# A decoder layer: the last chunk's attention output by halves, chunk 0's values in pass 0, gates behind the cross outputs

### What is the reference?

```python
x = x + attn(layernorm(x))     # 16 heads of 16, causal in blocks of 64 tokens, W_qkv, W_out, biases
x = x + xattn(layernorm(x), ctx, ctx, ...)
x = x + ffn(layernorm(x))      # relu MLP plus top-2 routing weights times one expert product

def xattn(x, k, v, Wh, wg_w, wo_w, gn_gamma, gn_beta):     # two heads of 128
    Q, K, V = x @ Wh, k @ Wh, v @ Wh                       # per head
    scores = einsum('bshe,bthe->bhst', Q, K) / sqrt(128)
    A = maximum(abs((scores * decay).sum(axis=0)), 1.0)    # summed over the batch of 16
    O = einsum('hst,bthe->bshe', A, V)
    Y = groupnorm(O) * gn_gamma + gn_beta
    return (relu(x @ wg_w) * Y) @ wo_w
```

### What does the change do?

At the start the load of chunk 0's context and of the cross weights no longer stand ahead of x's second chunk; the constants come in one load, and the context of chunks 0 to 2 in one. Five dummy products (`stay_awake`) stand on TensorE where chunk 0's values stood, and these are computed in pass 0. At the end the last chunk's attention output goes by halves (one sequence each) through transpose, eviction, projection, residual and statistics; the gate of chunk 2 moves behind its attention, those of chunks 3 to 7 move later, and the gates of chunks 4 to 7 now stand between the cross outputs.

```diff
@block.sync
             load_wqkv(1, ld_wk)
             load_wqkv(0, ld_wq)
-            sp.dma_start(const_sb[:, 3 * D:4 * D], const_in[:, 3 * D:4 * D]).then_inc(ld_wh, 16)
-            sp.dma_start(v_all[:, 0, :, :], ctx_in[0]).then_inc(ld_ctx0, 16)
+            load_wqkv(2, ld_wv)
             sp.dma_start(tiles(x_all[:, 1, :]), x_dram[:, 1]).then_inc(ld_x1, 16)
-            load_wqkv(2, ld_wv)
-            sp.dma_start(const_sb[:, 0:3 * D], const_in[:, 0:3 * D]).then_inc(ld_const, 16)
-            sp.dma_start(const_sb[:, 4 * D:], const_in[:, 4 * D:]).then_inc(ld_const, 16)
+            sp.dma_start(const_sb[:, :], const_in).then_inc(ld_const, 16)
...
-            sp.dma_start(v_all[:, 1:3, :, :], ctx_in.rearrange("c p k n -> p c k n")[:, 1:3]).then_inc(ld_ctx1, 16)
+            sp.dma_start(v_all[:, 0:3, :, :], ctx_in.rearrange("c p k n -> p c k n")[:, 0:3]).then_inc(ld_ctx0, 16)
...
@block.scalar, vector, tensor
                 else:
                     act.wait_ge(x1nT_ps, i)
                     copy_out(u_bank[1], x1nT_of(i - 1)[0], x1nT_hi)
-                if i == 1:
-                    early_values(2, g_bank[0])
+                if i < 2:
+                    early_values(2 * i, g_bank[0])
                 lay_mask(i, 2)
                 lay_mask(i, 3)
                 if i + 2 < NC:
...
             act.activation(mask_full[:, :], c_bank[:, :], ACT.Copy).then_inc(mask_full_sb, 1)
             act.wait_ge(mask_full_sb, 1)
             hT_out(0, g_bank[0])
-            early_values(0, o_bank)
             wqkv_part(2, ld_wv)
             act.wait_ge(ld_first, 16)
             k_out(0, g_bank[1])
...
                 for t, bank in enumerate(banks):
                     act.activation(moe[:, t, :], bank[:, 0:D], ACT.Copy,
                                    scale=rw[c % 2][:, t:t + 1]).then_inc(moe_sb, 1)
+
+            def attT_half(t, bank):
+                act.wait_ge(attT_ps, NC + t)
+                act.activation(attT[0][:, :, t * P:(t + 1) * P], halves(bank)[:, :, t * P:(t + 1) * P],
+                               ACT.Copy).then_inc(attT_hi, 1)
 
             act.wait_ge(kp_ps, 1)
             copy_out(g_bank[0], kT[:, :, :], kp_sb)
...
             exps(NC - 1, 3)
             probsT_out(NC - 1, 2)
             probsT_out(NC - 1, 3)
-            act.wait_ge(w_ps, 3)
-            gate_out(2, u_bank[0])
+            attT_half(0, g_bank[0])
             act.wait_ge(x1nT_ps, 7)
             copy_out(u_bank[2], x1nT_of(6)[0], x1nT_hi)
-            act.wait_ge(w_ps, 4)
-            gate_out(3, u_bank[3])
-            act.wait_ge(attT_ps, 8)
-            copy_out(g_bank[0], attT[0][:, :, :], attT_hi)
+            attT_half(1, u_bank[0])
+            act.wait_ge(vx_ps, 7)
+            copy_out(u_bank[3], v_all[:, 5, :, :], va_sb)
+            act.wait_ge(qp_ps, 7)
             act.wait_ge(sc_ps, 6)
             copy_out(u_bank[1], qpT[:, :, :], qp_sb)
-            act.wait_ge(w_ps, 5)
-            gate_out(4, u_bank[0])
-            act.wait_ge(vx_ps, 7)
-            copy_out(u_bank[2], v_all[:, 5, :, :], va_sb)
-            act.wait_ge(w_ps, 6)
-            gate_out(5, g_bank[1])
+            act.wait_ge(w_ps, 3)
+            gate_out(2, g_bank[0])
             act.wait_ge(x1nT_ps, 8)
-            copy_out(g_bank[0], x1nT_full, xf_sb)
+            copy_out(u_bank[2], x1nT_full, xf_sb)
             act.wait_ge(xf_sb, 1)
             act.activation(x1nT_of(7)[0], x1nT_full, ACT.Copy).then_inc(x1nT_hi, 1)
             act.wait_ge(vx_ps, 8)
             copy_out(u_bank[3], v_all[:, 6, :, :], va_sb)
-            act.wait_ge(w_ps, 7)
-            gate_out(6, u_bank[0])
+            act.wait_ge(w_ps, 4)
+            gate_out(3, u_bank[0])
+            act.wait_ge(w_ps, 5)
+            gate_out(4, g_bank[0])
             act.wait_ge(sh3, 1)
             on_out(0, o_bank)
-            act.wait_ge(w_ps, 8)
-            gate_out(7, u_bank[3])
+            act.wait_ge(w_ps, 6)
+            gate_out(5, u_bank[3])
             act.wait_ge(sh3, 2)
             on_out(1, u_bank[1])
             act.wait_ge(yT_ps, 1)
             y_out(0, 0, u_bank[2])
             y_out(0, 1, u_bank[2])
+            act.wait_ge(w_ps, 7)
+            gate_out(6, u_bank[0])
             act.wait_ge(z1_sb, 1)
             z_hi(0)
             act.wait_ge(sh3, 3)
...
             y_out(1, 1, u_bank[2])
             act.wait_ge(sh3, 4)
             on_out(3, o_bank)
+            act.wait_ge(w_ps, 8)
+            gate_out(7, u_bank[3])
             act.wait_ge(yT_ps, 3)
             y_out(2, 0, u_bank[2])
             y_out(2, 1, u_bank[2])
...
             dve.wait_ge(k_sb, 1)
             dve.wait_ge(parity_set, 1)
             dve.tensor_scalar(k_two[:, :, 0, :], kT[:, :, :], parity[:, 0:1], None, ALU.mult).then_inc(first_keys, 1)
-            dve.wait_ge(ld_const, 32)
+            dve.wait_ge(ld_const, 16)
             v_out(0, o_bank)
             hT_split(1, g_bank[1])
             for i in range(NC - 1):
...
             def values_out(c, bank):
                 dve.tensor_copy(v_all[:, c, :, :], halves(bank)).then_inc(vd_sb, 1)
 
+            def attT_lo_half(t, bank):
+                at = slice(t * P, (t + 1) * P)
+                dve.wait_ge(attT_hi, NC + t)
+                dve.tensor_tensor(attT[1][:, :, at], halves(bank)[:, :, at], attT[0][:, :, at].bitcast(F32),
+                                  ALU.subtract).then_inc(attT_lo, 1)
+
+            def add_half(t, bank):
+                xt = x_all[:, NC - 1, t * D:(t + 1) * D]
+                dve.wait_ge(y_ps, NC + t)
+                dve.wait_ge(xb_sb, TPC * NC)
+                dve.tensor_tensor(xt, bank[:, 0:D], xt, ALU.add).then_inc(x1_sb, 1)
+
+            def stats_half(t):
+                dve.wait_ge(x1_sb, NC + t)
+                dve.bn_stats(bn2[:, t, :], x_all[:, NC - 1, t * D:(t + 1) * D])
+
             soften(NC - 1, 0)
             soften(NC - 1, 1)
             soften(NC - 1, 2)
...
             norm2_stats(6)
             dve.wait_ge(vx_ps, 5)
             values_out(4, g_bank[0])
-            norm2(6)
             dve.wait_ge(vx_ps, 6)
             values_out(7, o_bank)
             dve.wait_ge(pv_ps, 15)
             att_out(NC - 1, 0, u_bank[1])
+            norm2(6)
             dve.wait_ge(pv_ps, 16)
             att_out(NC - 1, 1, g_bank[1])
+            attT_lo_half(0, g_bank[0])
             dve.wait_ge(x1nT_hi, 7)
             lo_of(u_bank[2], x1nT_of(6), x1nT_lo)
-            dve.wait_ge(attT_hi, 8)
-            lo_of(g_bank[0], attT, attT_lo)
-            add_attention(7, o_bank)
-            norm2_stats(7)
+            attT_lo_half(1, u_bank[0])
+            add_half(0, o_bank)
+            stats_half(0)
+            add_half(1, g_bank[1])
+            stats_half(1)
+            dve.drain()
+            for t in range(TPC):
+                dve.bn_aggr(mv2[:, t, :], bn2[:, t, :]).then_inc(ag2, 1)
             norm2(7)
             dve.wait_ge(x1nT_hi, 8)
             dve.tensor_tensor(x1nT_of(7)[1], x1nT_full, x1nT_of(7)[0].bitcast(F32), ALU.subtract).then_inc(x1nT_lo, 1)
...
                                           att[:, t, k * P:(k + 1) * P], ident)
                 mm.then_inc(attT_ps, 1)
 
+            def attention_half(t, bank):
+                pe.wait_ge(att_sb, TPC * (NC - 1) + t + 1)
+                for k in range(KT):
+                    mm = pe.transpose(bank[:, k * TOK + t * P:k * TOK + t * P + P], att[:, t, k * P:(k + 1) * P], ident)
+                mm.then_inc(attT_ps, 1)
+
             def cross_queries(c, bank, lo=None):
                 srcT = x1nT_of(c)
                 for gn, xn in ((0, 0), (1, 0), (0, 1)):
...
                     pe.wait_ge(w_sb, i - 1)
                 features(g_bank[0], wqkv, D, hT, k_ps, (hT_lo, i + 2))
                 if i == 0:
-                    pe.wait_ge(ld_const, 32)
+                    pe.wait_ge(ld_const, 16)
                     pe.wait_ge(mask_full_sb, 1)
                     for h in range(KT):
                         mm = pe.matmul(c_bank[:, h * P:(h + 1) * P], whT_sb[:, h, :], whT_sb[:, h, :],
...
                 if i > 0:
                     pe.wait_ge(x1_sb, i)
                 tokens(both(g_bank[1]), hT, wqkv, D, 2 * D, v_ps)
-                if i == 1:
-                    pe.wait_ge(q_sb, 3)
-                    cross_values(2, g_bank[0])
+                if i < 2:
+                    pe.wait_ge(q_sb, i + 2)
+                    if i == 0:
+                        pe.wait_ge(ld_ctx0, 16)
+                    cross_values(2 * i, g_bank[0])
                 turn_probs(i, 2)
                 turn_probs(i, 3)
                 if i + 2 < NC:
...
                 if i == 1:
                     pe.wait_ge(va_sb, 3)
                 if i == 0:
-                    pe.wait_ge(q_sb, 2)
-                    pe.wait_ge(ld_ctx1, 16)
+                    pe.wait_ge(va_sb, 1)
                     cross_values(1, g_bank[0])
                 if gated:
                     pe.wait_ge(wag_lo, 2)
```

(61 more changed lines are left out.)

### Where does the old version spend its time?

One profiled execution on the slowest core, in us unless ns is written; L12 is line 12 of the kernel. 1 busy time (PEld: TensorE's weight loads), 2 busy tenths in 40 slices (PEclk: granted clock), 3 DMA queues, 4 the chain that ended last, 5 costly groups with the idle time before them and its releaser, 6 DMA issues.

```text
span 206.9 us, 6003 instructions
## 1 busy us (share of the span) xinstructions
PE 199.8 (97%) x2412; PEld 188.3 (91%) x2412; DVE 160.2 (77%) x408; ACT 134.6 (65%) x268; POOL 84.9 (41%) x173
## 2 busy tenths in 40 slices
PE   7999999999999999999999999999899999999993
PEld 5698899999999999999998999997789999999993
DVE  1669689769779797898795886435899999998684
ACT  3656857948848948769578573354898877565520
POOL 3387855073082082274010010104689375664400
PEclk9999999999999999999999999999999999999999
DMA  6996691121121122211211200000000011030113
GB/s 180 362 373 141 227 297 40 23 59 32 24 52 29 36 48 51 47 28 41 57 30 21 59 3 0 3 0 0 0 5 0 0 54 51 0 100 7 52 54 101
DMA packets 14524, 13.89 MB, mean 67 GB/s; under 512 B 1952, under 2 KB 13088, under 8 KB 14368
## 3 DMA queue, kind: packets, MB, share of 16 engines
q1 hardware_dynamic: 14208, 13.39, 22.6%
q10 hardware_dynamic: 288, 0.12, 0.3%
HBM read 7.34 MB, written 2.10 MB: 46 GB/s over the span
## 4 chain that ended last, share of the span: by engine, by line
PE 77%; DVE 8%; ACT 6%; DMA 2%; POOL 1%; issue 1%; SPq 1%; DVEq 1%; POOLq 0%
PE g_bank L1226 15%; PE g_bank L1211 12%; PE u_bank L1211 8%; PE u_bank L1260 6%; PE u_bank L1197 4%; PE c_bank L1226 4%; PE c_bank L1308 4%; PE u_bank L1251 4%; PE o_bank L1275 4%; PE g_bank L1275 4%; DMA x_all<-in_x_dram 2%; PE g_bank L1295 2%; PE u_bank L1226 2%; ACT w_raw L600 2%; PE o_bank L1285 1%; PE g_bank L1327 1%
## 5 line engine op out<-in xcount | busy, mean ns | idle before, releaser
L311 POOL TENSOR_TENSOR ve<-mv,ln_eps 128x2 f32<-128x2 f32 x16 | 3.1, 195 | 79.9 <-DVE mv L803 79.9
L501 ACT ACTIVATE probs<-probs 128x512 f32<-128x512 f32 x32 | 20.2, 631 | 17.3 <-DVE probs L828 16.9
L828 DVE TENSOR_TENSOR probs<-u_bank,rowmax 128x512 f32<-128x512 f32 x32 | 22.1, 692 | 1.1
L826 DVE TENSOR_REDUCE rowmax<-u_bank 128x8 f32<-128x512 f32 x32 | 21.7, 677 | 0.9 <-PE u_bank L1251 0.9
L509 ACT ACTIVATE probsT<-u_bank 128x512 f32<-128x512 f32 x32 | 18.5, 596 | 5.3 <-PE u_bank L1260 5.3
L1260 PE MATMUL u_bank<-first_sb,probs 128*128 128x128 f32 x128 | 18.6, 275 | 0.4 <-ACT probs L501 0.4
L800 DVE BATCH_NORM_STATS2 bn<-x_all 128x6 f32<-128x256 f32 x32 | 12.0, 417 | 5.7 <-DMA x_all<-in_x_dram 5.4
L1260 PEld LDWEIGHTS u_bank<-first_sb,probs 128*128 128x128 f32 x128 | 14.4, 141 | 1.3 <-ACT probs L501 0.9
L505 ACT ACTIVATE u_bank<-mask_full 128x512 f32<-128x512 f32 x28 | 15.2, 616 | 0.0
L1211 PE MATMUL g_bank<-hT_hi,wqkv_hi 128*128 128x256 f32 x64 | 11.6, 303 | 0.1
L313 POOL TENSOR_TENSOR rs<-ve,minus_half 128x2 f32<-128x2 f32 x16 | 11.1, 696 | 1.3
(11 more groups left out here) (298 smaller groups left out, 613.6 us busy)
## 6 DMA issues: line engine op xcount, KB each, us to landing
v_pairs<-v_tok SPq DMA_DIRECT2D x32, 68.0 KB, 2.3
k_two<-kT SPq DMA_DIRECT2D x56, 32.0 KB, 2.0
out_dram<-x_all SPq DMA_DIRECT2D x7, 256.0 KB, 2.2
x_all<-in_x_dram SPq DMA_DIRECT2D x1, 1280.0 KB, 10.8
v_all<-in_ctx_dram SPq DMA_DIRECT2D x1, 1280.0 KB, 7.0
w_raw<-in_weights_dram SPq DMA_DIRECT2D x1, 1032.0 KB, 5.9
x_all<-in_x_dram SPq DMA_DIRECT2D x3, 256.0 KB, 5.2
wqkv_raw<-in_w_qkv_dram SPq DMA_DIRECT2D x3, 256.0 KB, 4.0
```

Of the source, the lines that this page charges most:

```text
L501: act.activation(p[:, :, :, :], p[:, :, :, :], ACT.Exp, scale=ATT_SCALE).then_inc(exp_sb, 1)
L826: dve.tensor_reduce(rowmax[:, j, :], bank, AX_X, ALU.max).then_inc(max_sb, 1)
L828: dve.tensor_tensor(probs[j][:, :, :, :].rearrange("p u h k -> p (u h) k"), bank, rowmax[:, j, :].unsqueeze(2).broadcast_to([P, TPC * KT * ...
```

### What were the times without the change?

| | |
|---|---|
| time, median of 3 runs | 208.71 us |
| profiled execution: its time, its span | 208.82 us, 206.9 us |
| TensorE (PE) busy | 199.8 us, 97% of the span |
| VectorE (DVE) busy | 160.2 us, 77% |
| ScalarE (ACT) busy | 134.6 us, 65% |
| GpSimd (POOL) busy | 84.9 us, 41% |
| granted TensorE clock | 1.00 |
| chain that ended last, by engine | PE 77%, DVE 8%, ACT 6%, DMA 2% |

### Did it help?

New time over old: 0.9952, so close to no change.

The changed kernel takes 207.52 us, the median of 20 runs, against 208.48 us for the kernel before: 0.96 us less, ratio 0.9952 with a 95% interval of 0.9941 to 0.9964. Its executions lie between 207.01 and 208.60 us, those of before between 208.11 and 208.85; two of the changed kernel's, at 210.54 and 211.72 us, count as slow runs (over 1.5% above its fastest) and are left out of the ratio. The profiled execution took 207.08 us.

The account below looks back on a forecast made before the run. TensorE, busy 97% of the span, was taken to bound the kernel. The end was counted as 0.8 us won and the start as even, giving 207.9 us, with a range of 206.7 to 209.3.

Parts of the forecast that it names:

- The mechanism of the end: First cross output to chunk 2's output projection: gates of chunks 4 to 6 (4.3 us) fill TensorE's waits; 0.8 us won.
- the halves: Last chunk's attention output: halves shorten its chain, leaving an estimated 0.9 us exposed at the transposes of chunks 6 and 7.
- what the missing gates expose: Before the first cross output: 4.3 us of gates leave, 0.9 us of chain is exposed, output starts some 3.4 us earlier.
- what the stretch behind can hold: First output to chunk 2's output projection: 18.2 us of TensorE work, ending 1.6 us earlier if TensorE alone set it.
- ScalarE's payback: Between cross outputs: two more 0.49 us gate evictions and waits for late gates pay back part, leaving 0.8 us won.
- the way to 209.6 us: Cross outputs: late gate evictions hold ScalarE's queue, pass 0 loses 0.6 us; slower by over 0.3% had chance 0.23.
- the start counted as even: Start and pass 0: load about 0.4 us sooner, chunk 0's values (1.13 us) leave the wait, return in pass 0; even.

### Why was the prediction right, and where its steps missed?

The forecast was 207.9 us, 0.8 us faster than 208.7; the measured gain is 0.96 us, at 207.52 against 208.48. The mechanism of the end was right. Two steps of the sum missed, in opposite directions, and nearly cancelled: the change's end part alone (late gates and halves) won 1.45 us by the medians, not 0.8, and its start part alone (order of loads, dummy products, chunk 0's values in pass 0) cost 0.62 us, not nothing. That the total came so close is partly luck.

**The main cause.** The kernel is faster because three gates, 4.3 us of TensorE's work, moved from ahead of the first cross output to between the outputs, where TensorE had been waiting for each chunk's normalization on VectorE, GpSimd and ScalarE. The last stretch ahead of the first output went from 25.53 to 21.85 us, the stretch behind it from 16.35 to 18.52, together 1.5 us less. The late gates pay only because the last chunk's attention output goes by halves, which shortens the chain that the gates had hidden. With the late gates and the halves alone, and the start as before, the kernel took 206.79 us against 208.24 (ratio 0.9928). With the gates put back ahead, in one block, and the rest of the change kept, the two stretches took 43.0 us, against 41.9 before and 40.4 with the change; the kernel took 210.34 us, and TensorE waited 1.91 and 0.67 us between the outputs.

**Right: what the missing gates expose, and what the stretch behind can hold.** The forecast let the first output come 3.4 us earlier; it came 3.7 us earlier. It put TensorE's work in the stretch behind at 18.2 us, ending 1.6 us earlier if TensorE alone set it; it measured 18.52 us and 1.57 us earlier. Counting products at their own duration, in place of TensorE's busy share, had found 2.4 us of waits where the busy time showed 1.5; 2.1 us were filled. The Trainium skill, page "Perfetto Trace Analysis", section "Identifying the Most-Contended Engine", says that the busy time of products is not a good measure of how close TensorE is to its limit, and names weight-load busy time beside the share of peak work (MFU). The trace agrees on the first: product busy time left 1.5 us idle, and 2.1 were filled. Weight loads, busy 12.34 of 16.35 us before and 17.15 of 18.52 after, left 4.0 us idle before, nearly twice what was filled. The Trainium skill, page "Perfetto Trace Analysis", section "Optimization Strategy", proposes interleaving stretches whose most-contended engines differ. The trace agrees: 4.3 us of gates put between outputs that waited on the other engines made that stretch 2.2 us longer.

**Right in kind, undersized: the halves.** The forecast said that halves shorten the last chunk's exposed chain, and gave 0.9 us as what stays exposed; it was 0.6. With the output whole again and the gates late, the first output came 1.85 us later than with the change. The two stretches then took 42.1 us against 41.9 before, and the kernel, which kept the changed start with its cost of 0.6 us, took 208.94 us against 208.24. So without the halves the late gates win nothing. That the halves win nothing without the late gates is less firmly shown, as the run with the gates ahead had them in another order than the kernel before.

**Missed: ScalarE's payback.** The step held that two more evictions of 0.49 us and the waits for the last gates would give back 0.8 of the 1.6 us. They gave back 0.3 us at most, by which the stretch of 18.52 us exceeds the 18.2 of the sum: ScalarE did wait 1.19 us for the gate of chunk 6, but TensorE had its next products at hand and was busy 18.52 of 18.52 us. ScalarE's longer list cost next to nothing here, as the gates gave TensorE work while it waited. For the same reason the way to 209.6 us, on which ScalarE's queue holds up the outputs, was not taken.

**Missed: the start counted as even.** The step took x's second load to come 0.4 us sooner and chunk 0's values in pass 0 to cost as much as the earlier start wins. The load did come sooner, but hardly any of it reached TensorE. In one traced execution each, with the start as before and only the end changed, VectorE began on the load at 7.97 us, the first scores came at 13.74 us and those of pass 1 at 26.99; in the changed kernel VectorE began at 7.59, and the scores came at 13.66 and 27.40. So the start wins 0.1 us, and pass 0 then loses 0.5 us, since chunk 0's products (0.9 us) delay the transposes of the probabilities there. In the profile of the kernel before the two look even (27.43 against 27.40), but its first scores came late, at 14.17. By the medians the start part alone took 208.86 us against 208.24 (ratio 1.0029).

The rest of the cost is scatter. Executions spread far more with chunk 0's values in pass 0: from 207.2 to 209.8 us, and one of 210.9, with the end part and these values moved; from 206.7 to 206.9 us with the end part alone; from 206.6 to 207.5 us with these values left out. The kernel before has single late executions too, one of 210.15 us in 18 beside 208.0 to 208.9. In one execution of 210.5 us, of a kernel with the values both in pass 0 and at the start, TensorE stopped for 1.63 us within pass 1's scores, while a 1.25 MB load filled the DMA engines and a block of instructions started at 27.8 us instead of about 24.6; after that stop the granted clock was 0.58 for 3.8 us. With this one load issued 5 us later, the changed kernel took 207.01 to 207.08 us in five runs, ratio 0.9936. So the load's place is shown to set the scatter. That it does so by the late block of instructions, and that each scattered execution stops in the same place, is inferred from the one trace. Why pass 0 matters for this was not tried, but the traces hint at it: with chunk 0's values in pass 0 the block started 1.2 to 4.5 us behind the issue of the load, without them 0.5 to 1.0 us.

### What carries over to other kernels?

Where a stage is limited by a chain through other engines, independent products kept for it can fill the waits, as the gates did here; but the stage they come from must be looked at again, as it may have hidden a chain behind them, and that chain has to be shortened along with the move. Size the waits by counting the products at their own duration, not from the busy share. When the trace shows more gain than the medians, look at where the profiled executions lie among the others, at the scatter, and at large loads that run while TensorE goes through many short instructions.

### What did the runs show of the hardware?

A data load can, it seems, hold up TensorE's own instructions. The trace shows 19 packets of 16 KB on an instruction queue of their own, over the same 16 DMA engines as the data; they are taken to be TensorE's, which ran some 4,800 products and weight loads. In one execution of 210.5 us such a packet started at 27.8 us, some 3 us later than with the late gates and halves alone, with the engines 99% taken by data; TensorE stopped for 1.63 us. After this idle stop the granted clock was half, 1.2 of 2.4 GHz, from 30.8 to 34.2 us, and the stretch from pass 1's scores to the last chunk's took 3.4 us longer than in the same kernel without the second set of products: 1.6 us the stop, by difference 1.8 us the clock. With the load issued 5 us later the changed kernel's runs, otherwise between 207.0 and 211.7 us, lay between 207.01 and 207.08 us.

The Trainium skill, page "Runtime: NRT & Kernel Launch", section "Instruction fetch mechanics", has blocks of 16 KiB with 256 instructions, fetched by the sequencer's own queue, at a cost that is mostly hidden. The trace agrees with the blocks: 19 packets of 16 KB, where 19 times 256 is 4,864. It agrees on the cost in ten of the eleven profiled executions, in which no such stop stands; in the eleventh, beside a full load, the cost was 1.63 us and what the clock took, and the measurement decides.
